# Softmax denominators of the block attention by GpSimd additions, VectorE and four transposes, with new instruction orders

**Trace summary.** How to read it: one execution, slowest core, us unless ns; L and a number is a source line. 1 busy time by engine, 2 the same in 40 slices (tenths; PEclk the granted TensorE clock), 3 DMA queues, 4 the chain that set the end, 5 groups by cost and what they waited for, 6 DMA issues and landing times.

```text
span 777.3 us, 21651 instructions
## 1 busy us (share of the span) xinstructions
PE 723.5 (93%) x8216; PEld 615.1 (79%) x8216; DVE 565.2 (73%) x2038; ACT 476.0 (61%) x1110; POOL 368.1 (47%) x432
## 2 busy tenths in 40 slices
PE   9898989999999999999998782999999999999993
PEld 7777778888888888888887561888888888888761
DVE  4356478898889888988897885565666666666497
ACT  2676676777777777777775430666666666665044
POOL 0112113434543554356334775455555555556584
PEclk9999999999999999999998985999999999999998
DMA  7422122333443344334211434787888888773898
GB/s 263 139 97 86 63 103 76 131 124 105 151 136 123 106 151 133 122 112 150 91 49 64 142 136 137 258 268 264 278 271 279 274 282 295 246 238 104 351 422 322
DMA packets 69354, 138.83 MB, mean 179 GB/s; under 512 B 10881, under 2 KB 41089, under 8 KB 67202
## 3 DMA queue, kind: packets, MB, share of 16 engines
q1 hardware_dynamic: 56386, 102.17, 39.7%
q0 software_dynamic: 12864, 35.28, 12.2%
HBM read 89.53 MB, written 47.87 MB: 177 GB/s over the span
## 4 chain that ended last, share of the span: by engine, by line
PE 75%; DVE 12%; DMA 5%; issue 3%; POOL 2%; ACT 2%; SPq 1%; POOLq 0%; DVEq 0%
PE banks L629 11%; PE banks L359 11%; PE banks L649 6%; PE banks L432 4%; PE banks L464 4%; PE banks L409 3%; PE banks L455 3%; PE banks L400 3%; PE banks L445 3%; PE banks L568 3%; PE banks L541 3%; PE banks L417 3%; PE banks L581 3%; DMA y<-yb_tile,idcol_tile 3%; PE banks L507 2%
## 5 line engine op out<-in xcount | busy, mean ns | idle before, releaser
L1479 POOL DMA_INDIRECT y<-yb_tile,idcol_tile x140 | 134.3, 959 | 106.4 <-DVE yb_tile L1318 99.4
L629 PE MATMUL banks<-spots_tile 128*128 128x128 f32 x1024 | 136.5, 277 | 0.0
L1318 DVE SCALAR_TENSOR_TENSOR yb_tile<-banks,spots_tile 128x256 f32<-128x256 f32 x140 | 67.7, 483 | 80.9 <-PE banks L649 54.9
L629 PEld LDWEIGHTS banks<-spots_tile 128*128 128x128 f32 x1024 | 125.6, 193 | 0.3 <-ACT spots_tile L853 0.2
L995 ACT ACTIVATE spots_tile<-w_expert_tile 128x512 f32 x128 | 79.8, 623 | 21.4 <-issue 21.3
L1456 POOL DMA_INDIRECT routed<-row_tile,idx_tile x64 | 62.5, 977 | 63.1 <-PE banks L477 47.5
L649 PE MATMUL banks<-w_expert_tile,spots_tile 128*128 x256 | 78.4, 388 | 0.8 <-DVE spots_tile L1305 0.6
L1431 POOL TENSOR_TENSOR rs_tile<-ve_tile,half_neg_tile 128x2 f32<-128x2 f32 x16 | 11.1, 694 | 143.3 <-DVE ve_tile L1107 143.3
L983 ACT ACTIVATE spots_tile<-banks 128x128 f32<-128x128 f32 x140 | 38.8, 277 | 63.6 <-PE banks L629 57.3
L1450 POOL DMA_INDIRECT routed<-row_tile,idx_tile x64 | 61.7, 964 | 28.8 <-issue 18.8
L359 PE MATMUL banks<-const_tile,spots_tile 128*128 128x128 f32 x292 | 59.0, 281 | 6.2 <-DMA spots_tile<-routed 5.1
(11 more groups left out here) (259 smaller groups left out, 1806.2 us busy)
## 6 DMA issues: line engine op xcount, KB each, us to landing
w_early_tile<-w_expert SPq DMA_DIRECT2D x48, 384.0 KB
spots_tile<-routed SPq DMA_DIRECT2D x128, 129.0 KB, 4.0
w_expert_tile<-w_expert SPq DMA_DIRECT2D x16, 768.0 KB, 4.5
w_expert_tile<-y SPq DMA_DIRECT2D x12, 1024.0 KB, 15.8
cT_tile<-ctxT SPq DMA_DIRECT2D x16, 384.0 KB, 3.0
routed<-zrow_tile SPq DMA_DIRECT2D x16, 258.0 KB, 3.5
xT_tile<-xT SPq DMA_DIRECT2D x16, 256.0 KB, 2.9
x_sb_tile<-x SPq DMA_DIRECT2D x16, 256.0 KB, 3.0
```

The source lines that it names most:

```text
L629: m = e.matmul(o[:, h * P:(h + 1) * P], wgu[s % WG][:, k * D + h * EI:k * D + (h + 1) * EI], xbT[s % 2][:, k * P:(k + 1) * P], start=k == ...
L1318: e.scalar_tensor_tensor(yb[s % YS][:, :], bank[6 + s % 2][:, 0:D], rowsb[s % ROWS][:, D:D + 1], rowsb[s % ROWS][:, 0:D], ALU.mult, ALU.ad ...
L1479: e.indirect_dma_start(y, bass.IndirectOffsetOnAxis(ap=idcol[n % ROWS][:, :], axis=0), yb[n % YS][:, :], None).then_inc(SEM[f"st_y{n % YS} ...
```

**Timings so far.**

| what | before |
|---|---|
| time, median of 3 | 780.76 us |
| profiled execution, its time and span | 779.11 us, span 777.3 us |
| PE busy in the span | 723.5 us (93%) |
| DVE busy | 565.2 us (73%) |
| ACT busy | 476.0 us (61%) |
| POOL busy | 368.1 us (47%) |

**Task.**

```python
# 1: x = layernorm(x + attention(x))
qk = q @ k.T
theta = 0.5 + 0.2 * sigmoid(qk) + 0.15 * tanh(qk) + 0.1 * relu(qk)
out = softmax(theta) @ v @ Wo.T + bo
# 2: x = layernorm(x + cross(x, ctx)); b = 16, n = 4 blocks of 64, h = 16 heads of 16
scores = einsum('bnqhd,bnkhd->bnhqk', qh, kh) / sqrt(16)
attn = softmax(scores, axis=-1)
out = einsum('bnhqk,bnkhd->bnqhd', attn, vh) @ out_proj_w.T + out_proj_b
# 3: x = layernorm(x + moe(x) + shared(x)); 4 experts of 32 in 2 of 4 groups per token
```

**Change tried.** The denominators are summed along the free axis before the transposes: GpSimd adds halves of each 64-column row three times (32, 16, 8 columns left), VectorE reduces the last 8 and takes reciprocals, ScalarE copies each over 16 columns, and TensorE transposes this with 4 transposes. `pe_den` and its mask matmuls go. ScalarE's copies back into `sha` and `shb` now wait for GpSimd's first addition. The banks of the transposes move, the first norm of a sequence is applied at the end of its own turn and not early in the next, `vec_route` is cut in two, `vec_r` reads PSUM three times a half in place of a chain, GpSimd's scatters come after its arithmetic and between the additions, and the orders of TensorE, ScalarE and VectorE change.

```diff
@@ -232,8 +229,12 @@
         mxb = [sa(f"mxb{u}", [P, 4, 4]) for u in range(2)]
         sha = sa("sha", [P, 4, 4 * CH])
         shb = sa("shb", [P, 4, 4 * CH])
-        rden = sa("rden", [P, CH])
+        dpart = sa("dpart", [P, T, 16, CH // 8])
+        dsum = sa("dsum", [P, T, DK, 4, 2])
+        rden = sa("rden", [P, T * DK * 4, 2])
+        rwide = zT[:, :, :].rearrange("p k (n d) -> p (k n) d", d=HD)
         num = sa("num", [P, DK, S])
+        tree = num[:, :, :].rearrange("p k (n c) -> p (k n) c", c=CH // 2)
         xc2 = [sa(f"xc2{u}", [P, T, D]) for u in range(2)]
         st2 = sa("st2", [P, T, 6])
         ag2 = sa("ag2", [P, T, 2])
@@ -350,6 +351,7 @@
 
 
         LAST = nseq - 1
+        TREE = 2
 
         def live(i):
...
@@ -484,7 +489,7 @@
             after(e, SEM["v_shb"], min(i + 1, nseq))
             for hf in range(DK):
                 for j in range(4):
-                    m = transpose(e, bank[(1, 2)[hf]][:, j * P:(j + 1) * P],
+                    m = transpose(e, bank[(2, 3)[hf]][:, j * P:(j + 1) * P],
                                   sha[:, j, hf * P:(hf + 1) * P])
             m.then_inc(SEM["p_pTa"], 1)
 
@@ -492,24 +497,12 @@
             e.wait_ge(SEM["a_shb"], i + 1)
             for hf in range(DK):
                 for j in range(4):
-                    m = transpose(e, bank[(2, 3)[hf]][:, j * P:(j + 1) * P],
+                    m = transpose(e, bank[(0, 1)[hf]][:, j * P:(j + 1) * P],
                                   shb[:, j, hf * P:(hf + 1) * P])
             m.then_inc(SEM["p_pTb"], 1)
 
-        def pe_den(e, i):
+        def pe_av2(e, i):
             e.wait_ge(SEM["a_pTb"], i + 1)
-            own = (sha[:, :, :].rearrange("p j x -> p (j x)").rearrange("p (n q) -> p n q", q=P),
-                   shb[:, :, :].rearrange("p j x -> p (j x)").rearrange("p (n q) -> p n q", q=P))
-            for n in range(NP):
-                for t in range(T):
-                    for a in range(2):
-                        group = 32 * (2 * t + a)
-                        m = e.matmul(bank[3][group:group + 32, 0:CH],
-                                     c("denmask")[:, 62 * a + 30 - 2 * n:62 * a + 62 - 2 * n],
-                                     own[t][:, n, a * CH:(a + 1) * CH], start=n == 0, stop=n == NP - 1)
-            m.then_inc(SEM["p_den"], 1)
-
-        def pe_av2(e, i):
             after(e, SEM["v_h1"], i - 1)
             own = (sha[:, :, :].rearrange("p j x -> p (j x)").rearrange("p (n q) -> p n q", q=P),
                    shb[:, :, :].rearrange("p j x -> p (j x)").rearrange("p (n q) -> p n q", q=P))
@@ -523,15 +516,12 @@
             m.then_inc(SEM["p_av2"], 1)
 
         def pe_spread(e, i):
-            e.wait_ge(SEM["v_rden"], i + 1)
-            for t in range(T):
-                for a in range(2):
-                    for g in range(DK):
-                        at = slice(g * S + t * P + a * CH, g * S + t * P + (a + 1) * CH)
-                        for j in range(4):
-                            dims = (2 * t + a) * D + g * P + 32 * j
-                            m = e.matmul(bank[3][32 * j:32 * j + 32, at], c("spread")[:, dims:dims + 32], rden[:, :],
-                                         start=True, stop=True)
+            e.wait_ge(SEM["a_rwide"], i + 1)
+            for t in range(T):
+                for hf in range(DK):
+                    at = (t * DK + hf) * 8
+                    m = transpose(e, bank[3][:, hf * S + t * P:hf * S + (t + 1) * P],
+                                  rwide[:, at:at + 8, :].rearrange("p n d -> p (n d)"))
             m.then_inc(SEM["p_spread"], 1)
 
         def pe_out2(e, i):
@@ -788,28 +778,26 @@
                     pe_gate(e, t - 4)
                 if live(t):
                     pe_v(e, t)
-                if live(t - 1):
-                    pe_x1T(e, t - 1)
+                if live(t):
+                    pe_prT(e, t)
                 if live(t - 2):
                     pe_pTb(e, t - 2)
-                if live(t):
-                    pe_k(e, t)
-                if live(t):
-                    pe_prT(e, t)
-                if live(t - 2):
-                    pe_den(e, t - 2)
                 if live(t):
                     if t == 0:
                         e.wait_ge(SEM["v_setup"], 4)
                     pe_av1(e, t)
+                if live(t - 1):
+                    pe_x1T(e, t - 1)
+                if live(t):
+                    pe_k(e, t)
+                if live(t - 4):
+                    pe_rank(e, t - 4)
                 if live(t - 2):
                     pe_av2(e, t - 2)
                 if live(t - 2):
                     pe_spread(e, t - 2)
                 if live(t - 1):
                     pe_q(e, t - 1)
-                if live(t - 4):
-                    pe_rank(e, t - 4)
                 if live(t - 2):
                     pe_out2(e, t - 2)
             pe_x2T(e, LAST - 1)
@@ -859,6 +847,7 @@
             m.then_inc(SEM["a_z"], 1)
 
         def act_k(e, i):
+            e.wait_ge(SEM["p_k"], i + 1)
             for k in range(DK):
                 for hh in range(2):
                     places = slice(0, 4, 3) if hh == 0 else slice(1, 3)
@@ -923,17 +912,27 @@
             e.activation(f, f, ACT.Exp, scale=HD ** -0.5).then_inc(SEM["a_sha"], 1)
 
         def act_shb(e, i):
+            e.wait_ge(SEM["v_shb"], i + 1)
             f = shb[:, :, :].rearrange("p j x -> p (j x)")
             e.activation(f, f, ACT.Exp, scale=HD ** -0.5).then_inc(SEM["a_shb"], 1)
 
         def act_pTa(e, i):
             e.wait_ge(SEM["p_pTa"], i + 1)
-            m = e.activation(sha[:, :, :].rearrange("p (h j) x -> p h (j x)", h=DK), banks[:, 1:3, :], ACT.Copy)
+            e.wait_ge(SEM["g_tree"], TREE * 2 * i + 1)
+            e.activation(sha[:, :, :].rearrange("p (h j) x -> p h (j x)", h=DK), banks[:, 2:4, :], ACT.Copy)\
+                .then_inc(SEM["a_pTa"], 1)
 
         def act_pTb(e, i):
             e.wait_ge(SEM["p_pTb"], i + 1)
-            m = e.activation(shb[:, :, :].rearrange("p (h j) x -> p h (j x)", h=DK), banks[:, 2:4, :], ACT.Copy)
+            e.wait_ge(SEM["g_tree"], TREE * 2 * i + TREE + 1)
+            m = e.activation(shb[:, :, :].rearrange("p (h j) x -> p h (j x)", h=DK), banks[:, 0:2, :], ACT.Copy)
             m.then_inc(SEM["a_pTb"], 1)
+
+        def act_rwide(e, i):
+            e.wait_ge(SEM["v_rden"], i + 1)
+            e.activation(rwide[:, :, :],
+                         rden[:, :, :].rearrange("p n (s o) -> p (n s) o", o=1).to_broadcast([P, T * DK * 4 * 2, HD]),
+                         ACT.Copy).then_inc(SEM["a_rwide"], 1)
 
         def act_num(e, i):
             e.wait_ge(SEM["p_av2"], i + 1)
@@ -1007,38 +1006,40 @@
                     act_z(e, t)
                 if live(t - 4):
                     act_sc(e, t - 4)
-                if live(t - 1):
-                    act_norm1(e, t - 1)
                 if live(t - 2):
                     act_sha(e, t - 2)
+                if live(t - 2):
+                    act_shb(e, t - 2)
                 if live(t):
                     act_vo(e, t)
                 if live(t):
                     act_tanh(e, t)
                 if live(t - 2):
                     act_pTa(e, t - 2)
-                if live(t - 2):
-                    act_shb(e, t - 2)
-                if live(t):
-                    act_pr(e, t)
                 if live(t - 4):
                     act_gates(e, t - 4)
+                if live(t):
+                    act_pr(e, t)
+                if live(t):
+                    act_prT(e, t)
                 if live(t - 2):
                     act_pTb(e, t - 2)
-                if live(t - 1):
-                    act_x1T(e, t - 1)
-                if live(t):
-                    act_prT(e, t)
-                if live(t - 4):
-                    act_row(e, t - 4)
-                if live(t - 2):
-                    act_num(e, t - 2)
-                if live(t):
-                    act_k(e, t)
+                if live(t - 2):
+                    act_rwide(e, t - 2)
                 if live(t - 3):
                     act_norm2(e, t - 3)
                 if live(t - 1):
+                    act_x1T(e, t - 1)
+                if live(t - 4):
+                    act_row(e, t - 4)
+                if live(t - 2):
+                    act_num(e, t - 2)
+                if live(t):
+                    act_k(e, t)
+                if live(t - 1):
                     act_q(e, t - 1)
+                if live(t):
+                    act_norm1(e, t)
                 if live(t):
                     act_v(e, t)
             act_x2T(e, LAST - 1)
@@ -1078,11 +1079,11 @@
         def vec_r(e, i, ch):
             e.wait_ge(SEM["p_vo"], i + 1)
             for t in range(T):
-                m = e.tensor_scalar(r_sb[i % 2][:, t:t + 1], bank[(6, 4)[t]][:, D:D + 1],
-                                    c_bqbk[:, 0:1], None, ALU.add)
-            ch(m)
```

(119 more changed lines are left out.)

**Estimate beforehand.** TensorE bounds the loop before the change (25.8 us of a 26.2 us turn), VectorE after it. A turn of 24.9 us, 1.3 us less over 14 turns, saves 18 us with the tail unchanged: 762 us, range 744 to 783 us.

**After the run.** The edit cost 4.0% of the run time.

The changed kernel took 811.76 us (807.11 to 814.68), against 779.64 us in the runs beside it: a ratio of 1.040, 95% interval 1.037 to 1.043. It is slower by 32 us.

What follows compares the result with a forecast made beforehand.

Steps and rivals of the forecast that it cites:

- the new orders of the instructions: Engine orders in the loop over sequences: the prediction gave them no term; it summed each engine's work per turn.
- TensorE bounds the loop: Loop over sequences before the change: TensorE busy 315.0 of 320 us, 25.8 us a turn, VectorE close behind with 22.9.
- The relief of TensorE: TensorE per turn: denominator matmuls (2.2 us) and spreading matmuls (1.1 us) go, 4 transposes (0.55 us) come; net 2.75 us less.
- VectorE becomes the bound: Loop after the change: VectorE has 23.9 us of work a turn beside its waits, while TensorE would allow 23.4 us.
- GpSimd's additions: Six additions over 512, 256 and 128 columns a half on GpSimd: about 5 us a turn, over 11.7 us.
- the way to the other side: GpSimd's additions come late between scatters, ScalarE and transposes wait, VectorE's SBUF operations stall: 1 us more a turn, 795 us.
- the tail stays: Outside the 14 turns that hold the second attention: the tail was forecast to stay as it was.
- The chance of slower: Whole kernel: 0.15 for slower, against 0.76 for faster by over 0.5% and 0.09 for within 0.5%.
- the expected gain: The 14 turns that hold the second attention: likeliest turn 24.9 us, 1.3 us less each, 18 us in all.

**Why the prediction was wrong.**

The forecast was 762 us with 744 to 783; the kernel took 811.8.

- **The step that failed: the new orders of the instructions, priced at nothing. They cost 34 us.** The prediction took each engine's work per turn, added and subtracted what the denominators change, and read the new turn from the sums; the new orders had no term, and the tail was to stay. With the denominators of before put back under the new orders, and so without any addition on GpSimd, the kernel took 814.2 us against 780.5: 9.2 us more up to the first block attention, 13.5 in the 15 turns that follow, 10.2 behind them. That is the main cause of the measured time. The first of the three lies ahead of all work on denominators; to the second the places chosen there for the mask matmuls and the reciprocal may add, which was not taken apart. The new denominators on top of it are worth next to nothing (814.2 to 811.8 us): without the cost of their additions they would save 24 us, and the additions take 21 of these back.
- **That TensorE bounds the loop held for the kernel before.** In eleven of its turns TensorE was busy 286.3 of 287.0 us.
- **The relief of TensorE, put at 2.75 us a turn, was sized at nearly double.** The prediction added two groups of denominator matmuls, one for each exponential tile, at 13.8 us each. But they run interleaved, four instructions (two of each group) starting within 0.02 us of each other, and each group's busy time covers the same stretch. Taken together over eleven turns of before, the denominator matmuls and then the spreading matmuls (start:end, length, TensorE's busy time with these lines alone, that of its weight loads):

```profile
120.17:407.14 286.97, 12.11 (x704) 10.33 (x704) 1.00 0.36 119
```

```profile
120.17:407.14 286.97, 12.05 (x704) 10.80 (x704) 1.00 0.36 119
```

That is 1.1 us a turn for each, not 2.2 and 1.1. The new transposes took 7.2 us in eleven turns (0.66 us a turn, 0.55 by the prediction), which leaves 1.5 us a turn; TensorE's busy time as a whole fell by 15.3 us in eleven turns, 1.4 each. The Trainium skill, "TensorEngine Tiling (Array Packing)", section "Overview", has the array work as several independent tiles for small matmuls; the trace fits that: four 128x32 matmuls start within 0.02 us though each is recorded at 0.22 us. It does not prove it, as records of full-size matmuls overlap too (eight transposes of 0.27 us each came one per 0.11 us).

- **That VectorE becomes the bound, with 23.9 us of work a turn, was close in size and wrong in kind.** VectorE was busy 24.0 us a turn, its stalls included, but no engine's busy time set the turn of 26.6 us; TensorE's was 24.6. The new orders put the transposes of the first softmax early on TensorE and half of the routing ahead of that softmax on VectorE, so one turn became a serial ring (in one turn 15.0 us on VectorE, 1.1 on ScalarE and 10.7 on TensorE). The turn of a ring can't be read from the sum of each engine's work. TensorE waited for the first softmax in each of its turns: 20.8 us in eleven turns after the change, 6.8 with the old denominators under the new orders, 6.7 with the additions cut, and not at all in the kernel before.

- **GpSimd's additions took the relief back, on VectorE's part of that ring: 21 us.** The prediction priced them at 5 us a turn of GpSimd's own time (5.2 measured), off the path, and set their effect on VectorE as the way to the other side only. With the additions cut to one column and everything else in place the kernel took 790.6 us instead of 811.8. VectorE then needed 14.5 us less for the same instructions in eleven turns, and TensorE's wait for the first softmax fell from 20.8 to 6.7 us. The Trainium skill, "SBUF — State Buffer", section "Who interferes with whom", says that a GpSimd instruction and a VectorE instruction with two SBUF inputs, or in a mode that uses both ports, take one shared pair of ports, that whoever issues first keeps it for its whole instruction, and that the other is blocked until then. The trace agrees in the blocking: the comparison of 128x8 took 1.86 us in four of eleven turns and ended within 0.1 us of GpSimd's addition, and 0.17 us in each of eleven turns when the additions were cut. On who goes first it does not: the comparison had started at 195.51 us, ahead of the addition (196.04), and still ended with it. VectorE had a larger stall in the kernel before (2.3 us at the median, against 0.16 at best), where the scaling of the first softmax's maximum ended as the last of GpSimd's four 256-column additions did. There TensorE had other work ready and waited 0.7 us in eleven turns. The larger stall cost nothing before; the smaller one lengthened the turn after.

- **The ends were not priced at all ("the tail stays"): 18 us measured.** They belong to the orders: 9.2 and 10.2 us were lost there with the old denominators under the new orders as well, and with the additions cut alone they stayed (10.2 and 9.7 us). In the changed kernel the first turns lost 8.1 us. The second turn, after and then before (start:end, length, then busy time of TensorE, its weight loads, VectorE, ScalarE and GpSimd, and the granted clock):

```profile
26.27:52.26 25.99, 17.91 (x138) 14.26 (x136) 6.37 (x26) 13.72 (x38) 3.30 (x7) 0.87 0.34 116
```

```profile
26.25:44.14 17.89, 15.13 (x137) 12.29 (x135) 7.55 (x27) 11.62 (x36) 3.23 (x6) 1.00 0.45 151
```

TensorE had the transposes of the first softmax ahead of work that was ready, and waited 3.3 us there; it waited 3.0 us more for ScalarE's value copies, which stand behind the norm that was moved into its own turn. Its granted clock over that turn was 0.87 against 1.00: after those idle times eight matmul instructions took 3.78 us at the lower of its two levels (1.2 GHz), 1.97 us at 2.4 GHz in the turn before. Behind the last block attention, 10.2 us went to GpSimd's backlog of scatters: the last one ended 60.9 us behind the start of that attention's maximum, against 50.8 before. One of the two groups of scatters, after and then before (shortest, median and longest ns, first and last start in the stretch):

```profile
L1485 POOL DMA_INDIRECT routed<-row_tile,idx_tile x20: 956/960/1062, 451.5 to 510.2; - x20
```

```profile
L1456 POOL DMA_INDIRECT routed<-row_tile,idx_tile x20: 956/960/1037, 427.5 to 478.5; - x20
```

The root of the second norm stood ahead of the eight scatters of its turn and waited 6.9 us for VectorE; 28 scatters of 1.27 us then ran back to back, where the kernel before had 20 left. The experts' rows are loaded 4.7 us after the last scatter in both kernels. With TensorE's and ScalarE's order in the first two turns and GpSimd's in the last put back in part, and nothing else, the kernel took 801.6 us, 10 us less. The rest of this term, 4.1 us at the start and 4.7 us at the end, was not taken apart by a run and stays open.

- **The way to the other side (additions late between scatters, 1 us more a turn, 795 us) named one of the two mechanisms.** The chance of slower was put at 0.15. VectorE's stalls against the additions came and cost 1.4 us a turn; with the relief beside them a turn grew by 0.5 us. ScalarE and the transposes, which it had wait for the additions, did not wait in those eleven turns. It lacked the ring and the ends.

- **What is left of the expected gain.** With the additions cut and both ends reordered the kernel took 781.8 us, level with before. From the first block attention to the last it gave back 7.9 us (376.6 against 384.5), and the start and the stretch behind the last one still took 3.7 and 6.4 us more than before. So with additions at no cost to VectorE the new denominators' relief only pays for what the new orders still cost. Whether the new denominators gain anything in the old orders stays open: the one kernel built for it took 836.9 us by waits that its own order of GpSimd's work brought.

**What to carry to other kernels.**

When a change moves instructions as well as work, the new orders are a term of their own, and here they were the largest. Before adding up groups of small matmuls, look whether they interleave: the busy time of one stretch counts, not the sum of its groups. Moving work to GpSimd is free only where the VectorE instructions beside it have slack behind them, so follow the ring that ends each turn, not each engine's share. A new steady order has to be read at its first and last turns as well, where a queue such as the scatters drains alone.

**What the runs showed of the hardware that was not expected.**

- A VectorE comparison on 8 columns takes 1.86 us when a GpSimd scatter runs as it starts and an addition of 512 columns follows, in four of eleven turns; in six others it started 0.1 us into such a scatter and took 0.17 us. The 17 eight-wide maxima that ran wholly inside such additions took 0.15 to 0.17 us.
- A VectorE instruction that has started can be passed by GpSimd instructions that start later: the comparison by one addition (0.53 us later), and in the kernel before the 128x2 multiplication that started at 155.46 us by three of 256 columns, the last of which started at 157.01.
- The 64 instructions of the denominators, recorded at 0.22 us each and starting in fours, finish in 1.1 us; they are the trace's two entries for each of 32 calls.
- Moving two matmul calls of 0.2 us each made the kernel 13 us slower: VectorE then waited 10.5 us for them in eleven turns, and TensorE's wait for the first softmax grew from 20.8 to 29.5 us.
